# Attention scores of two heads on two 64-row halves of the array, with maxima and k copies placed by DMA

### What is the reference?

```python
q, k, v = (split_heads(x @ W.T) for W in (Wq, Wk, Wv))   # 16 heads of 8
q, k = _apply_rope(q, cos, sin), _apply_rope(k, cos, sin)
scores = jnp.einsum('bhqd,bhkd->bhqk', q, k) / jnp.sqrt(jnp.float32(D_K))
scores = jnp.where(causal, scores, jnp.float32(-1000000000.0))
probs = jax.nn.softmax(scores, axis=-1)
attn = jnp.einsum('bhqk,bhkd->bhqd', probs, v)
x = _layernorm(x + attn.reshape(b, s, D_MODEL) @ Wo.T)
```

### What does the change do?

- The rows of a group are laid out anew: each 64-row half holds two heads, interleaved by head `jp` and part `r`, and there are two copies of k, one for each `jp`, in which DMA writes only that head's rows. The multiplications that made `km` on VectorE, ScalarE and GpSimd go, and so do GpSimd's memsets of the spare rows.
- A score matmul runs over 64 partitions; the two heads of a pair stand behind one another in the program, on rows 0 to 63 and 64 to 127, and write neighbouring banks. A step covers two heads, and there are six steps for a group each for maxima and exponents.
- One matmul of 512 columns writes the causal mask of the four diagonal blocks. The off-diagonal scores take no mask and go to `omax`; VectorE takes the larger of both in `split_maxima`.
- The maxima go from PSUM to a small tile `top`, and DMA places them in the rows of `qk`. Ten DMAs of 32 or 64 KB (among them one of zeros) and two for the maxima stand in the place of three of 128 KB for a group.
- Maxima and exponents take strict turns over three pairs of banks (0 to 5). The instruction streams are ordered by `MAX_AT`, `EXP_AT` and `VALUES_AT`.

```diff
-MAX_ORDER = (0, 3, 1, 2)
-MROW = 3 * P // 4
+PAIRS = (1, 0)
+APARTS = (((0, 0, P), (1, P, P), (2, 2 * P, P), (3, 3 * P, P)), ((1, 0, P), (2, P, 2 * P)), ((3, 0, 3 * P),))
+MAX_AT = ((0, 1), (2, None), (3, 4), (5, None))
+EXP_AT = ((0, None), (1, 2), (3, None), (4, 5))
+VALUES_AT = ((), (0,), (1, 2, 3), ())
...
-        maskb = sb("maskb", [P, P], BF16)
+        maskb = sb("maskb", [P, NC, P], BF16)
...
-        qk = sb("qk", [P, NG + 2, S], F32R)
-        km = sb("km", [P, NG, 4, S], F32R)
+        qk = sb("qk", [P, 3, NG, S], F32R)
+        top = sb("top", [8, 2, S], F32R)
+        zrows = sb("zrows", [P // 4, S])
...
-        rmax2 = sb("rmax2", [P, NC, P], F32R)
+        omax = sb("omax", [P, 2, NC, 4])
+        rmax2 = sb("rmax2", [P, NC, 8], F32R)
...
-                            after(b_done, 48 * (t + lag - 1) + 12 * to + 12)
-                        if later(t, lag) or to >= 2:
-                            after(km_dve, 4 * (t + lag) + to - 1)
-                            after(km_pool, 4 * (t + lag) + to - 1)
-                            after(km_act, 8 * (t + lag) + 2 * to - 2)
+                            after(b_done, 24 * (t + lag - 1) + 6 * to + 6)
                         elif to == 0:
                             after(stacks_ready, 1)
+                            after(constants, 1)
                         if to == 0:
                             after(rope_lo, 2 * (t + lag + 1))
-                        rows = slice(32 * to, 32 * to + 32)
-                        step = NG + to % 2 - to
-                        for r, (first, apart) in enumerate(((1, 1), (0, 2), (1, 2))):
-                            sp.dma_start(qk[32 * r:32 * r + 32, to:to + step + 1:step, :].bitcast(F32),
-                                         den[rows, first:first + apart + 1:apart, :].bitcast(F32)).then_inc(fill[to], 16)
+                        for r, (q, k) in enumerate(((1, 2), (0, 2), (1, 3))):
+                            sp.dma_start(qk[r:P:4, 0, to, :].bitcast(F32),
+                                         den[32 * to:32 * to + 32, q, :].bitcast(F32)).then_inc(fill[to], 16)
+                            for jp in range(2):
+                                sp.dma_start(qk[4 * jp + r:P:8, 1 + jp, to, :].bitcast(F32),
+                                             den[32 * to + jp:32 * to + 32:2, k, :].bitcast(F32)).then_inc(fill[to], 16)
+                        sp.dma_start(qk[3:P:4, 0, to, :].bitcast(F32), zrows[:]).then_inc(fill[to], 16)
+
+                    if has(t, lag := int(g == 3)):
+                        to = (g + 1) % NG
+                        after(m_out, 4 * (t + lag) + to + 1)
+                        for x in range(2):
+                            sp.dma_start(qk[64 * x + 3:64 * x + 16:4, 0, to, :].bitcast(F32),
+                                         top[4 * x:4 * x + 4, to % 2, :].bitcast(F32)).then_inc(q_top[to], 16)
...
             nc.gpsimd.affine_select(out=maskb[:], in_=maskb[:], compare_op=ALU.is_ge, fill=NEG, base=0,
-                                    pattern=[[-1, P]], channel_multiplier=1).then_inc(ready, 1)
+                                    pattern=[[0, NC], [-1, P]], channel_multiplier=1).then_inc(ready, 1)
 
...
-                if u == 2 and k == 0 and (which := group_after(t, g, 3)) is not None:
-                    lag, to = which
-                    pool.wait_ge(fill[to], 48 * (t + lag + 1))
-                    nc.gpsimd.tensor_tensor(km[:, to, 2, :], qk[:, NG + to % 2, :].bitcast(F32),
-                                            heads[:, 2:3].to_broadcast([P, S]), ALU.mult).then_inc(km_pool, 1)
...
-            def exponentials(t, s, k):
-                g, u = divmod(s, 4)
-                act.wait_ge(b_done, 48 * t + 3 * s + k + 1)
-                if k == 0 and u == 0 and (g > 1 or later(t, 0)):
+            def exponentials(t, g, b):
+
+                act.wait_ge(b_done, 24 * t + 6 * g + b + 1)
+                if b == 0 and (g > 1 or later(t, 0)):
                     act.wait_ge(pv_done, 4 * t + g - 1)
-                blocks = BSTEPS[k]
+                jp, k = PAIRS[b // 3], b % 3
+                blocks, bank = BSTEPS[k], 2 * ((2 * b + 1) % 3)
                 first, width = SEG[blocks[0]], sum(S - P * i for i in blocks)
-                nc.scalar.activation(pexp[:, g % 2, u, first:first + width], ps[:, 3 + k, 0:width],
+                nc.scalar.activation(pexp[:, g % 2, 2 * jp:2 * jp + 2, first:first + width], ps[:, bank:bank + 2, 0:width],
                                      ACT.Exp, scale=SCALE).then_inc(b_exp, 1)
...
-                if s % 4 in (2, 3) and k == 0 and (which := group_after(t, s // 4, 3)) is not None:
-                    lag, g = which
-                    j = 2 * (s % 4) - 3
-                    act.wait_ge(fill[g], 48 * (t + lag + 1))
-                    nc.scalar.activation(km[:, g, j, :], qk[:, NG + g % 2, :].bitcast(F32), ACT.Copy,
-                                         scale=heads[:, j:j + 1]).then_inc(km_act, 1)
...
-                    nc.scalar.activation(qk[MROW:P, g, :], ps[MROW:P, MISC, :], ACT.Copy).then_inc(m_out, 1)
+                    if g == 0 and has(t, 0):
+                        act.wait_ge(q_top[2], 32 * (t + 1))
+                    if g == 1 and later(t, 0):
+                        act.wait_ge(q_top[3], 32 * t)
+                    if g > 1:
+                        act.wait_ge(q_top[g - 2], 32 * (t + 1))
+                    nc.scalar.activation(top[:, g % 2, :], ps[0:8, MISC, :], ACT.Copy).then_inc(m_out, 1)
...
-            def maxima(t, s, k):
-                if (step := maxima_of(t, s, k)) is None:
+            def maxima(t, g, a):
+                if (which := group_after(t, g, 2)) is None:
                     return
-                lag, g, jp, i, number = step
-                if number % 4 == 0:
-                    if jp == 0:
-                        pe.wait_ge(km_dve, 4 * (t + lag) + g + 1)
-                    else:
-                        pe.wait_ge(km_pool, 4 * (t + lag) + g + 1)
-                    pe.wait_ge(km_act, 8 * (t + lag) + 2 * g + jp + 1)
-                    if jp == 0 and later(t, lag):
-                        pe.wait_ge(zeroed, 4 * (t + lag - 1) + g + 1)
-                if later(t, lag) or number >= 2:
-                    pe.wait_ge(a_max, 32 * (t + lag) + number - 1)
-                width = P * (i + 1)
-                for j in range(2):
-                    bank, at = (0, j * width) if number % 2 == 0 else (1 + j, 0)
-                    nc.tensor.matmul(ps[:, bank, at:at + width], qk[:, g, P * i:P * (i + 1)],
-                                     km[:, g, 2 * jp + j, 0:width], start=(at == 0), stop=False, skip_group_check=True)
-                for j in range(2):
-                    bank, at = (0, j * width) if number % 2 == 0 else (1 + j, 0)
-                    last = nc.tensor.matmul(ps[:, bank, at + P * i:at + width], idb[:], maskb[:], start=False, stop=True,
-                                            skip_group_check=True)
+                lag, to = which
+                first = 6 * (4 * (t + lag) + to)
+                if a == 0:
+                    pe.wait_ge(fill[to], 160 * (t + lag + 1))
+                if not isinstance(t, int) or 24 * t + 6 * g + a - 1 > 0:
+                    pe.wait_ge(b_exp, 24 * t + 6 * g + a - 1)
+                elif first + a > 2:
+                    pe.wait_ge(a_max, first + a - 2)
+                jp, part = divmod(a, 3)
+                bank = 2 * (2 * a % 3)
+                q, k = qk[:, 0, to, :], qk[:, 1 + jp, to, :]
+                if part == 0:
+                    for j in range(2):
+                        nc.tensor.matmul(ps[:, bank + j, :], idb[:], maskb[:].rearrange("p c n -> p (c n)"), start=True, stop=False,
+                                         skip_group_check=True)
+                for i, at, width in APARTS[part]:
+                    keys = P * i if part == 0 else 0
+                    for j in range(2):
+                        rows = slice(64 * j, 64 * j + 64)
+                        last = nc.tensor.matmul(ps[:, bank + j, at:at + width], q[rows, P * i:P * (i + 1)], k[rows, keys:keys + width],
+                                                start=(part > 0), stop=True, skip_group_check=True)
                 last.then_inc(a_done, 1)
 
-            def exponents(t, s, k):
-                g, u = divmod(s, 4)
-                if u == 0 and k == 0:
-                    pe.wait_ge(m_out, 4 * t + g + 1)
-                step = 3 * s + k
-                if later(t, 0) or step >= 3:
-                    pe.wait_ge(b_exp, 48 * t + step - 2)
-                at = 0
+            def exponents(t, g, b):
+                if b == 0:
+                    pe.wait_ge(q_top[g], 32 * (t + 1))
+                ahead = group_after(t, g, 2)
+                if ahead is not None:
+                    pe.wait_ge(a_max, 6 * (4 * t + g + 2) + b)
+                else:
+                    pe.wait_ge(a_max, 6 * NG * NB)
```

(127 more changed lines are left out.)

12 lines of the change are left out of this document (2 added, 10 removed).

### What does the profiler show before the change?

How to read it: one execution, slowest core, us unless ns; L and a number is a source line. 1 busy time by engine, 2 the same in 40 slices (tenths; PEclk the granted TensorE clock), 3 DMA queues, 4 the chain that set the end, 5 groups by cost and what they waited for, 6 DMA issues and landing times. The chain is left out here.

```text
span 834.5 us, 16060 instructions
## 1 busy us (share of the span) xinstructions
PE 718.0 (86%) x4873; PEld 520.4 (62%) x4873; DVE 574.7 (69%) x1605; ACT 525.8 (63%) x1078; POOL 479.5 (57%) x677
## 2 busy tenths in 40 slices
PE   4899999999999999999997688889999999987700
PEld 1566665655656656566664465688788888876600
DVE  2777777777777776767772666758878778775536
ACT  1176756666566667576665576438788787876504
POOL 5265645655555546564544755552788788887520
PEclk8699999999999999999998989999999999999955
DMA  3412214225242061421601700082576675665343
GB/s 107 94 34 73 56 31 129 57 78 95 50 119 64 19 152 35 122 57 31 141 1 58 245 15 1 13 301 77 139 185 156 170 183 152 172 178 145 70 114 101
DMA packets 52902, 83.86 MB, mean 100 GB/s; under 512 B 10561, under 2 KB 35009, under 8 KB 47841
## 3 DMA queue, kind: packets, MB, share of 16 engines
q1 hardware_dynamic: 38160, 42.58, 19.7%
q0 software_dynamic: 14672, 40.43, 18.3%
HBM read 51.51 MB, written 18.90 MB: 84 GB/s over the span
## 5 line engine op out<-in xcount | busy, mean ns | idle before, releaser
L600 ACT ACTIVATE pexp<-ps 128x512 f32<-128x512 f32 (+1 forms) x384 | 194.1, 528 | 133.2 <-PE ps L701 129.6
L819 DVE TENSOR_REDUCE rmax<-ps 128x2 f32<-128x256 f32 (+3 forms) x256 | 207.8, 820 | 85.6 <-PE ps L688 81.7
L577 POOL TENSOR_SCALAR_AFFINE_SELECT pexp<-pexp 128x256 f32<-128x256 f32 x256 | 98.1, 407 | 174.1 <-ACT pexp L600 170.9
L701 PE MATMUL ps<-qk,km 128*128 128x512 f32 (+3 forms) x512 | 177.4, 392 | 1.6 <-ACT pexp L600 1.5
L684 PE MATMUL ps<-km,qk 128*128 128x128 f32 (+3 forms) x512 | 133.6, 343 | 7.3 <-DVE rmax L819 4.6
L701 PEld LDWEIGHTS ps<-qk,km 128*128 128x128 f32 x512 | 89.5, 193 | 78.1 <-ACT pexp L600 61.8
L1565 DVE TENSOR_TENSOR hl<-h,hh 128x256 fp32r<-128x256 f32 (+1 forms) x180 | 90.2, 517 | 33.9 <-ACT hh L1193 31.3
L1104 POOL DMA_INDIRECT accd<-early_sb,idx x58 | 96.1, 1656 | 28.7 <-issue 15.9
L684 PEld LDWEIGHTS ps<-km,qk 128*128 128x128 f32 x512 | 88.3, 195 | 21.5 <-DVE rmax L819 9.0
L715 PE MATMUL ps<-pexp,vaug 128*32 128x512 f32 (+3 forms) x1024 | 95.7, 448 | 2.4 <-POOL pexp L577 2.4
L1094 POOL DMA_INDIRECT xg<-xd,idx x58 | 60.7, 1046 | 33.1 <-DVE idx L1540 17.3
(11 more groups left out here) (228 smaller groups left out, 1580.3 us busy)
## 6 DMA issues: line engine op xcount, KB each, us to landing
qk<-den SPq DMA_DIRECT2D x96, 128.0 KB, 2.4
wd<-w_own SPq DMA_DIRECT2D x8, 1024.0 KB, 6.7
w_stage<-w SPq DMA_DIRECT2D x18, 256.0 KB, 6.2
xq<-xT SPq DMA_DIRECT2D x8, 256.0 KB, 3.2
xv<-xT SPq DMA_DIRECT2D x8, 256.0 KB, 2.9
xres<-xr SPq DMA_DIRECT2D x8, 256.0 KB, 2.9
xd<-xn SPq DMA_DIRECT2D x8, 256.0 KB, 4.3
accd<-early_sb SPq DMA_DIRECT2D x8, 256.0 KB, 3.6
```

The source lines that it names most:

```text
L577: nc.gpsimd.affine_select(out=blk, in_=blk, compare_op=ALU.is_ge, fill=0.0, base=0, pattern=[[0, 2], [1, P]], channel_multiplier=-1).then_ ...
L600: nc.scalar.activation(pexp[:, g % 2, u, first:first + width], ps[:, 3 + k, 0:width], ACT.Exp, scale=SCALE).then_inc(b_exp, 1)
L701: last = nc.tensor.matmul(ps[:, 3 + k, at:at + S - P * i], km[:, g, u, P * i:P * (i + 1)], qk[:, g, P * i:S], start=(at == 0), stop=True, ...
L819: nc.vector.tensor_reduce(rmax[:, g % 2, i, 2 * jp:2 * jp + 2], scores, AX.X, ALU.max).then_inc(a_max, 1)
```

### What were the times without the change?

| | before |
|---|---|
| Median of 3 runs | 837.13 us |
| The profiled execution's own time | 836.36 us |
| Its span in the trace | 834.5 us |
| TensorE (PE) busy | 718.0 us (86%) |
| VectorE (DVE) busy | 574.7 us (69%) |
| ScalarE (ACT) busy | 525.8 us (63%) |
| GpSimd (POOL) busy | 479.5 us (57%) |
| Mean granted TensorE clock | 0.947 |

### What happened to the run time?

New time over old: 1.1726, so slower.

The changed kernel took 979.98 us (median of 4 runs, 978.05 to 987.73) against 836.44 us (4 runs) for the kernel before: a ratio of 1.1726, 95% interval 1.1685 to 1.1766. It is 17% slower.

A forecast was written before the change was run, and what follows sets the result against it. It took TensorE to bound the attention before and VectorE after the change, TensorE close behind. A batch falling from 52 to 45 us saves 8 x 7 = 56 us, giving about 781 us, range 750 to 820 us.

The forecast's parts named there:

- TensorE is the limit of the kernel before: In the attention TensorE is busy 49.13 of 50 us; a batch takes about 52 us, eight some 415 us.
- Two heads on two 64-row halves overlap: Score matmuls, run one at a time before, would partly overlap, taking perhaps 10 us of TensorE from a batch.
- This and the masks take 13 us of TensorE from a batch: TensorE's score work per batch: perhaps 10 us less from overlapping heads, some 3 us less from masks with fewer instructions.
- VectorE becomes the limit at 36 us, TensorE close behind, a batch takes 45 us: In the attention VectorE, keeping the maxima, needs about 36 us a batch and waits for others; batch put at 45 us.
- The other side: halves that do not overlap, strict turns and small DMAs, 853 us: Strongest way to a slower kernel: TensorE waits in the attention, batch 54 us, about 853 us; chance of slower 0.08.

### Why was the prediction wrong?

I forecast 781 us; it took 980 us. A batch is the work of one sequence, from the transposes of its normalised rows to those of the next; numbers for a batch are means of seven, the last of which are shorter, unless a full batch is named.

- *TensorE is the limit of the kernel before.* Right: it is busy 45.9 of the 49.4 us of a batch. I took a batch for 52 us, from counts in a window; the full ones take 54.5 us.
- *Two heads on two 64-row halves overlap.* Right. Eight score matmuls take 0.50 us on two halves, and 0.94 us when both heads are put on the same half.
- *This and the masks take 13 us of TensorE from a batch.* The mechanism was right and the size was not: with extra matmuls holding the clock at 0.96, TensorE's own work was about 39.2 us a batch, 6.7 us less than before. In the full batches, at 0.99, it was 43.7 us against 52.3 us, 8.5 us less.
- *VectorE becomes the limit at 36 us, TensorE close behind, a batch takes 45 us.* This is the step that failed. VectorE's 36 us were right (36.5 us in a full batch), but a full batch takes 75.1 us, TensorE is busy for 58.4 us of it, and neither engine is the limit. I added up busy times at the full clock, as if the streams would keep each other fed; that VectorE "also waits for others" had no price, and neither the new waits of TensorE nor the clock were in the sum.
- *The other side: halves that do not overlap, strict turns and small DMAs, 853 us.* The direction came true, but not for these reasons: the halves overlap, TensorE waits for a DMA only once in the seven batches (0.3 us), and its waits at the turns over the banks are about 3 us a batch. The small DMAs came to matter only when the larger waits were gone: with VectorE's order mended, TensorE waits 10.8 us, five times in all, for exponentials that ScalarE holds back until such DMAs have landed.

The main cause: TensorE, with less work of its own, runs into waits for the other engines, its idle time grows from 3.5 to 14.7 us a batch, and the granted clock of these batches falls from 0.99 to 0.74. Its work, which takes about 39.2 us at a clock of 0.96, then takes 51.4 us. A batch loses 11.2 us to waits and about 12.2 us to the clock and gains 6.7 us from the smaller work: 16.7 us together. Two runs show that the clock is a cause and not only a sign. With 58 useless matmuls added to each batch, 12.7 us of them on average, in the places where TensorE waited, the kernel took 916 us, 64 us less. And with one line changed, so that VectorE takes the maxima in the order in which TensorE issues them, it took 886 us, 94 us less, and of 71.6 us saved in seven batches 57.1 us were busy time of the same instructions at a clock of 0.91. The second run adds no matmuls, so it shows that fewer waits alone raise the clock.

The largest trigger is that order. The new table of VectorE's reduces puts some ahead of work that TensorE issued earlier: a rotation of a projection then stands behind a reduce whose scores TensorE has still to compute, and TensorE waits up to 1.7 us for the PSUM bank that the rotation frees. The second is the chain of the layer norm over VectorE and GpSimd: GpSimd's steps in it take about 5 us before as after, TensorE has less to do meanwhile, and its wait at the end of the chain grew from 15.8 to 34.1 us over eight of them. With the order mended, moving that chain earlier gave another 15 us (871 us).

What stays open: with the order mended and the norm earlier the kernel is still 4% slower than the one before, at a clock of 0.89 and with 10 us of waits a batch. How much of the rest is the clock is not settled: with the order mended and 18 useless matmuls added to a batch at the longest wait, four of five runs stayed at 885 to 888 us with hardly more clock, and the fifth, whose clock in the batches rose to 0.96, took 874.9 us. Nor is it settled what holds the clock down beside the waits: with both heads on one half TensorE was busy 50.00 of 50 us and still had 0.50. Whether the change would be faster with every new wait removed was not tried.

### What carries over to other kernels?

When a change shortens the work of the engine that sets the pace, list what that work was hiding, and look for the fixed latencies and in-order neighbours that come to the surface; a sum of busy times leaves out both the waits and the clock. TensorE's busy time is worth something only at the clock it was measured at: read the granted clock of the stretch first, and the time of an untouched instruction (here the value matmuls, 605 ns before and 1060 ns after), before explaining any other row. When steps are regrouped, check that each engine's stream has the new steps in the order in which their producer issues them. And when several executions were timed, check that the one with the trace is like the others.

### What did the runs show of the hardware?

- Two matmuls over 64 partitions on different halves of the array run side by side also where the program puts four on one half and then four on the other: 0.50 us for the eight in both orders, and 0.94 us with all on one half. The Trainium skill, page "TensorE: Matmul & The Clock Gate", section "Part 3: Packing small matmuls — row/col tiling", says that a weight load overlaps running matmuls only on other rows. The longer time on one half is in line with that, but does not prove it, since the record models the ends of matmuls.
- A TensorE whose record shows no wait can still run at the lower clock: 50.00 of 50 us busy at 0.50, with its score matmuls on one half of the rows. Why is not known.
- Placing rows by DMA costs the queue about 0.6 us of issue for each DMA, at three sizes alike: the median is 0.59 us for 128 KB before and for 64 and 32 KB after. Twelve for a group take over 7 us of the queue. TensorE itself waited for one only once (0.3 us), but ScalarE waited 4.3 us and more for the last of them in each full batch, against 1.1 to 1.9 us before.
